# Int8 feed-forward weights made and split inside the attention stage of a cross-attention and feed-forward kernel

## The edit

The codes of one group f are loaded, made floats and split in each block b = f of attention, by GpSimd and ScalarE, and the result is stored to a buffer in device memory (`w_dram`). Stage 3 loads the finished parts from there: high parts and the small W2 parts first, the low parts of the codes behind. Whether any low part is used is gathered along the way and known at the end of attention; the branch stands ahead of the first block, which then runs two passes or three like the others. In stage 3 the transposes of the next h go to banks 0, 0, 1, 1 instead of 0 to 3, one or two places earlier; ScalarE's `begin` of a block's first group stands at the end of the loop body before; three small layernorm operations go from VectorE to GpSimd.

```diff
 # attention, SyncE
+            def load_codes(f):      # codes of W1 and W2 and a row of scales: three loads
...
+            def keep_made(f):
+                sp.wait_ge(code_lo, f + 1)
+                sp.wait_ge(s_lo, f + 1)
+                sp.wait_ge(lo_summed, f + 1)
+                sp.dma_start(one(w_dram, f).rearrange("o p n -> (o p) n").bitcast(F32),
+                             made[:, :].bitcast(F32)).then_inc(made_kept, 16)
...
                 for t in range(3):
                     store_x2(b - 1, t)
+                keep_made(b)
+                load_codes(b + 1)
 # attention, GpSimd
                 norm(b, 1)
+                codes_ready(b)          # waits for codes_in and for the store of block b - 1
+                gather_lo(b - 1, 1 - par)
+                float_scaled(b)         # 128x128
+                float_codes(b)          # 128x896, int32 to float
                 add_bo(b - 1, 0)
                 norm(b, 2)
+                scale_codes(b)          # 128x128
                 add_bo(b - 1, 1)
                 norm(b, 3)
+                lo_codes(b)             # 128x896
                 head.finish_ln(pool, b + 2)
                 add_bo(b - 1, 2)
                 norm(b + 1, 0)
+                lo_scaled(b)            # 128x128
                 add_bo(b - 1, 3)
             def end():
+                gather_lo(LAST, 1)
+                pool.wait_ge(any_lo, NF + 1)
+                nc.gpsimd.partition_all_reduce(lo_all[:, :], lo_any[:, :], P, RMAX).then_inc(all_lo, 1)
...
                 ff_head.on_gpsimd(pool)
                 for t in range(TT):
                     add_bo(LAST, t)
-                for f in range(UNDER):
-                    ff_head.code_lo(pool, f)
 # attention, ScalarE
+            def hi_codes(f):
+                act.wait_ge(codes_in, f * 48 + 48)
+                wait(act, made_kept, f * 16)
+                nc.scalar.activation(made[:, CODE_HI], codes[:, DW:DW + CODES], ACT.Identity,
+                                     bias=minus_zero[:, 0:1]).then_inc(code_hi, 1)
...
                     if g == 0:
                         a_his(b - 1, 1 - par, 3)
+                        hi_codes(b)
                     else:
                         a_his(b, par, g - 1)
+                    if g == 2:
+                        hi_scaled(b)        # 128x128
+                    if g == 3:
+                        sum_lo(b, par)      # 128x896, absolute values summed
 # attention, VectorE
                 for t in range(TT):
-                    if t < UNDER:
-                        ff_head.dequantise(dve, t)
                     project(LAST, t)
-                    if t < UNDER:
-                        ff_head.split_lo(dve, t)
-                        ff_head.peak_of_lo(dve, t)
 # feed-forward: the weights
     def load_w(sp, f):
-        ...
+        sp.dma_start(w[f][:, W_FIRST].bitcast(F32), w_dram[f, :, W_FIRST].bitcast(F32)).then_inc(w_in[f], 16)
+    def load_w_lo(sp, f):
+        sp.dma_start(w[f][:, CODE_LO].bitcast(F32), w_dram[f, :, CODE_LO].bitcast(F32)).then_inc(w_lo_in, 16)
 # feed-forward, first block: dequantise, split_hi, split_lo, code_lo and peak_of_lo taken out
 # feed-forward, the next h
-        TURN_H = {11: 2, 12: 2, 13: 3, 14: 4}
+        TURN_H = {11: 1, 12: 1, 13: 2, 14: 2}
+        BANK_H = (0, 0, 1, 1)
 # feed-forward, ScalarE
+                if exists(b + 1):
+                    begin(b + 1, 0)
 # feed-forward, TensorE
             start()
-            body(0, 0, True)
             pe.wait_ge(lo_known, 1)
             used = pe.value_load(lo_used[0:1, 0:1], min_val=0, max_val=1)
             with pe.If(used != 0):
-                others(True)
+                sequences(True)         # the first block, then as others()
             with pe.Else():
-                others(False)
+                sequences(False)
```

More of the change, by code:

```diff
@@ L46 @@
 DW = DM - NS * P
-CODES = DM + NS * P
-CODE_HI, CODE_LO = slice(0, CODES), slice(CODES, 2 * CODES)
-W2_HI, W2_LO = slice(2 * CODES, 2 * CODES + DW), slice(2 * CODES + DW, 2 * CODES + 2 * DW)
+CODES = NS * P + DM
+CODE_HI = slice(0, CODES)
+W2_HI, W2_LO = slice(CODES, CODES + DW), slice(CODES + DW, CODES + 2 * DW)
+W_FIRST = slice(0, CODES + 2 * DW)
+CODE_LO = slice(CODES + 2 * DW, 2 * CODES + 2 * DW)
 W_ROW = 2 * CODES + 2 * DW
@@ L65 @@
 LAST = BATCH - 1
-AHEAD = 2
-UNDER = AHEAD
-LOADS = 4
+UNDER = 2
 class AttentionHead:
@@ L448, in bank_of, with attention @@
     return ORDER[(what, b if isinstance(b, int) else BATCH // 2)] % 2
-def attention(nc, head, ff_head, x, mask, k_dram, v_dram, x2_dram, w_q, w_o, k_diag, v_diag):
+def attention(nc, head, ff_head, x, mask, k_dram, v_dram, x2_dram, w_q, w_o, k_diag, v_diag, ff_weights, w_dram):
     with ExitStack() as ctx:
@@ L473, in attention @@
         bias = sb("bias", [P, 2, TT, KEYS])
+        q1, q2, s2 = ff_weights
+        codes = sb("codes", [P, DW + CODES], I32)
+        s2_row = sb("s2_row", [P, DW])
+        scaled = sb("scaled", [P, DW])
+        made = sb("made", [P, W_ROW], F32R)
+        lo_sum = sb("lo_sum", [P, 2])
+        minus_zero = sb("minus_zero", [P, 1])
+        lo_any, lo_all, lo_used = ff_head.of_lo
         score = ctx.enter_context(nc.psum_tensor("score", [P, TT, 512], F32))
@@ L486, in attention @@
         exp_done, totalled, inverted, normed = (sem(n) for n in ("exp_done", "totalled", "inverted", "normed"))
+        codes_in, made_kept, zero_set, any_set = (sem(n) for n in ("codes_in", "made_kept", "zero_set", "any_set"))
+        code_f, code_hi, code_lo, lo_summed = (sem(n) for n in ("code_f", "code_hi", "code_lo", "lo_summed"))
+        s_raw, s_f, s_hi, s_lo = (sem(n) for n in ("s_raw", "s_f", "s_hi", "s_lo"))
+        any_lo, all_lo = sem("any_lo"), sem("all_lo")
         block = ctx.enter_context(nc.Block())
@@ L510, in load_x @@
                     head.load_x(sp, b)
+            def load_codes(f):
+                if exists(f):
+                    sp.dma_start(codes[:, 0:DM], one(q2.rearrange("(f p) n -> f p n", p=P), f)
+                                 .rearrange("o p n -> (o p) n")).then_inc(codes_in, 16)
+                    sp.dma_start(codes[:, DM:2 * DM].rearrange("p (k n) -> p k n", n=P),
+                                 one(q1.rearrange("(k p) (f n) -> f p k n", p=P, n=P), f)
+                                 .rearrange("o p k n -> (o p) k n")).then_inc(codes_in, 16)
+                    sp.dma_start(s2_row[:, :], one(s2, f)[:, 0:DW].rearrange("o n -> (o n)").partition_broadcast(P)
+                                 ).then_inc(codes_in, 16)
+            def keep_made(f):
[4 more added lines that the diff above has]
+                             made[:, :].bitcast(F32)).then_inc(made_kept, 16)
             def load_mask(b, par):
@@ L558, in start @@
                 load_v(0, 0)
+                load_codes(0)
             def body(b, par):
@@ L571, in body @@
                     sp.wait_ge(score_full, BATCH * KT)
+                    sp.wait_ge(made_kept, 16 * UNDER)
                     ff_head.on_sync(sp)
@@ L583, in end @@
                     sp.wait_ge(x2_out[t], 16 * BATCH)
+                sp.wait_ge(made_kept, 16 * NF)
             run(sp, start, body, end)
@@ L599, in norm, with float_scaled, scale_codes, float_codes @@
                                             ALU.mult).then_inc(normed, 1)
+            def float_scaled(f):
+                nc.gpsimd.tensor_scalar(scaled[:, :], codes[:, 0:DW], -ZERO_POINT, 0.5,
+                                        ALU.add, ALU.mult).then_inc(s_raw, 1)
+            def scale_codes(f):
+                pool.wait_ge(s_raw, f + 1)
+                nc.gpsimd.tensor_tensor(scaled[:, :], scaled[:, :], s2_row[:, :], ALU.mult).then_inc(s_f, 1)
+            def float_codes(f):
+                nc.gpsimd.tensor_scalar(made[:, CODE_LO].bitcast(F32), codes[:, DW:DW + CODES], -ZERO_POINT, None,
+                                        ALU.add).then_inc(code_f, 1)
+            def lo_codes(f):
+                pool.wait_ge(code_f, f + 1)
+                pool.wait_ge(code_hi, f + 1)
+                nc.gpsimd.tensor_tensor(made[:, CODE_LO], made[:, CODE_LO].bitcast(F32),
+                                        made[:, CODE_HI].bitcast(F32), ALU.subtract).then_inc(code_lo, 1)
+            def lo_scaled(f):
+                pool.wait_ge(s_hi, f + 1)
+                nc.gpsimd.tensor_tensor(made[:, W2_LO], scaled[:, :], made[:, W2_HI].bitcast(F32),
+                                        ALU.subtract).then_inc(s_lo, 1)
+            def codes_ready(f):
+                if exists(f):
+                    pool.wait_ge(codes_in, f * 48 + 48)
+                    wait(pool, made_kept, f * 16)
+            def gather_lo(f, par):
+                if exists(f):
+                    pool.wait_ge(lo_summed, f + 1)
+                    pool.wait_ge(any_lo, f + 1)
+                    nc.gpsimd.tensor_tensor(lo_any[:, :], lo_any[:, :], lo_sum[:, par:par + 1],
```

(144 more changed lines are left out.)

31 lines of the change are left out of this document (2 added, 29 removed).

## What the kernel has to compute

```
x = x + attention(layernorm(x), ctx, mask)        # 16 heads of 32, 77 keys
h = layernorm(x) * gamma + beta
y = silu(h @ W1 + b1)                             # W1: 512 x 2048
out = x + 0.5 * (y @ W2 + b2)                     # W2: 2048 x 512
# W = (codes - 128) * scale, codes int32, one scale per group of 128 rows and column
```

## Where the time went without the edit

| what | value |
|---|---|
| median of 3 runs | 2075.62 us (2073.71 to 2078.22) |
| profiled execution: time, span | 2072.12 us, 2070.3 us |
| busy in the span: PE, DVE, ACT, POOL | 94%, 84%, 65%, 50% |
| TensorE clock, mean | 0.985 of full speed |
| 500 to 700 us (attention), of 200 us: PE, DVE, ACT, POOL | 193.62, 172.75, 136.35, 65.85 us |
| 1400 to 1800 us (feed-forward), of 400 us: PE, DVE, ACT, POOL | 395.78, 358.28, 281.33, 262.72 us |

### One profiled run, no edit

The page is one execution under the profiler, slowest core; times in us unless marked ns, Lnnn a source line. Parts: engine busy times, 40 slices in busy tenths (PEclk is TensorE's granted clock), DMA queues, the critical chain, the costliest instruction groups (busy, mean ns, idle before and its releaser), DMA issues.

```text
span 2070.3 us, 33727 instructions
## 1 busy us (share of the span) xinstructions
PE 1936.6 (94%) x9186; PEld 1549.1 (75%) x9186; DVE 1741.6 (84%) x2567; ACT 1350.6 (65%) x2824; POOL 1025.7 (50%) x793
## 2 busy tenths in 40 slices
PE   6678999999999999788799999999999999999998
PEld 6567888887888888655577777777777777777776
DVE  3478888888888888589689989988899899889988
ACT  3267666666676766355476667667767676777675
POOL 1023333232332323356476667566756666676665
PEclk9889999999999999999999999999999999999999
DMA  9812223322222222341001100110011011101100
GB/s 217 182 45 62 77 78 101 96 84 79 86 81 76 81 76 68 117 132 49 23 19 42 41 22 21 41 41 9 32 42 41 1 41 41 42 0 41 41 21 21
DMA packets 150506, 124.77 MB, mean 60 GB/s; under 512 B 89248, under 2 KB 105888, under 8 KB 150384
## 3 DMA queue, kind: packets, MB, share of 16 engines
q1 hardware_dynamic: 150384, 123.51, 20.7%
HBM read 79.83 MB, written 43.65 MB: 60 GB/s over the span
## 4 chain that ended last, share of the span: by engine, by line
PE 40%; DVE 10%; issue 5%; ACT 2%; POOL 1%; DVEq 0%; ACTq 0%; POOLq 0%
PE g_bank L1589 9%; PE g_bank L1592 8%; PE z_bank L1620 7%; PE z_bank L1623 7%; PE s_bank L1604 6%; DVE y L1490 5%; DVE z_sum L1505 3%; PE g_bank L1565 1%; PE g_bank L1635 1%; ACT y L1396 1%; DVE stats L1084 1%; POOL hT L1325 0%; ACT z_part L1413 0%; DVE mv L1093 0%; PE z_bank L1622 0%
## 5 line engine op out<-in xcount | busy, mean ns | idle before, releaser
L1490 DVE SCALAR_TENSOR_TENSOR y<-g_bank,s_col,y 128x512 f32<-128x512 f32 x768 | 574.9, 749 | 109.6 <-ACT y L1396 78.0
L1333 POOL TENSOR_TENSOR a<-y,a 128x512 fp32r<-128x512 f32 x256 | 331.7, 1296 | 261.4 <-ACT y L1405 261.3
L1589 PE MATMUL g_bank<-hT,w 128*128 128x512 f32 x1024 | 421.1, 411 | 25.1 <-DVE y L1490 10.3
L1592 PE MATMUL g_bank<-hT,w 128*128 128x512 f32 x1024 | 405.1, 396 | 0.0
L598 POOL TENSOR_TENSOR prob<-prob,inv 128x1232 f32<-128x1232 f32 x64 | 144.2, 2253 | 431.7 <-DVE inv L780 431.7
L1505 DVE SCALAR_TENSOR_TENSOR z_sum<-z_bank,s_col,z_sum 128x512 f32<-128x512 f32 x496 | 346.7, 742 | 2.6 <-PE z_bank L1623 2.6
L1345 POOL TENSOR_TENSOR z_sum<-z_sum,z_part 128x512 f32<-128x512 f32 x224 | 291.4, 1301 | 99.2 <-ACT z_part L1413 91.8
L1620 PE MATMUL z_bank<-a,w 128*128 128x512 f32 x768 | 312.0, 406 | 10.6 <-DVE z_sum L1505 9.3
L1623 PE MATMUL z_bank<-a,w 128*128 128x512 f32 x768 | 303.5, 395 | 0.0
L1413 ACT ACTIVATE z_part<-z_bank,s_col 128x512 f32<-128x512 f32 x224 | 154.2, 688 | 221.1 <-PE z_bank L1623 218.9
L1589 PEld LDWEIGHTS g_bank<-hT,w 128*128 128x128 f32 x1024 | 193.1, 189 | 121.3 <-DVE y L1490 60.0
(11 more groups left out here) (104 smaller groups left out, 3081.0 us busy)
## 6 DMA issues: line engine op xcount, KB each, us to landing
x_sb<-in_x SPq DMA_DIRECT2D x16, 1024.0 KB, 5.8
res<-in_x SPq DMA_DIRECT2D x64, 256.0 KB, 2.9
x_kept_dram<-res SPq DMA_DIRECT2D x64, 256.0 KB, 2.0
x<-x_kept_dram SPq DMA_DIRECT2D x16, 1024.0 KB, 5.3
out_x<-x SPq DMA_DIRECT2D x64, 256.0 KB, 2.4
k_kept_dram<-k_out SPq DMA_DIRECT2D x32, 154.0 KB, 6.4
k_diag<-k_kept_dram SPq DMA_DIRECT2D x64, 77.0 KB, 3.5
v_kept_dram<-v_out SPq DMA_DIRECT2D x9, 512.0 KB, 2.7
```

Source lines behind the costliest of these rows:

```text
L1333: nc.gpsimd.tensor_tensor(a[:, f % 2, LO, :], y[:, f % 2, :], a[:, f % 2, HI, :].bitcast(F32), ALU.subtract).then_inc(a_lo, 1)
L1490: nc.vector.scalar_tensor_tensor(out=y[:, f % 2, :], in0=g_bank[k][:, :], scalar=s1_col[:, k, f:f + 1], in1=y[:, f % 2, :], op0=ALU.mult, ...
L1589: nc.tensor.matmul(g_bank[k][:, :], w[f][:, hi], hT[par][:, HI, k, :], start=True, stop=False)
L1592: nc.tensor.matmul(g_bank[k][:, :], w[f][:, hi], hT[par][:, LO, k, :], start=False, stop=True).then_inc(g_full, 1)
```

## Forecast, written ahead of the run

It placed the gain in the first feed-forward block and the price in attention, where TensorE hardly idles: -47 - 4 - 6 + 22 = -35 us, giving 2040 us, range 2010 to 2066.

## Measured

Change in run time: +0.19%.

The changed kernel takes 2079.09 us (median of 16 runs, 2075.83 to 2082.78) against 2075.05 us of the kernel before (16 runs): a ratio of 1.0019, interval 1.0012 to 1.0027. So nothing was won; it is 0.2% slower.

The account below looks back on a forecast made before the run.

Parts of the forecast that it names:

- With ready weights the first feed-forward block falls from 127 us to 70: First feed-forward block: without weight-making, TensorE's third pass and the idle time before the second block, 70 us instead of 127.
- The branch, moved ahead of that block, keeps 5 of its 10 us, the rest hides: 47 us saved in all: Ahead of the first feed-forward block: some 5 of the branch's 10 us hide under the hT chain; about 57 - 10 = 47 saved.
- Attention ends 4 us sooner, even after GpSimd's reduction: End of attention: without dequantise between the last projections it ends perhaps 4 us sooner, even with GpSimd's reduction placed there.
- Small gains in the feed-forward, 6 us: Feed-forward blocks: less VectorE work, earlier banks for h's transposes and ScalarE's earlier begin may give half a microsecond each, 6 us.
- ScalarE's passes cost attention 22 us: Attention: two 128x896 ScalarE passes and a small one ahead of the pT copies cost 1 to 2 us a block, 22 in 16.
- The strongest way to the other side: Attention: if weight store and next codes were 5 us late every block, ScalarE would hold TensorE 80 us; time 2100 us.

## Review

### Why the prediction was wrong

The prediction was 2040 us, 35 less than before; measured were 2079.09. The main cause of the measured outcome is the place of one load in SyncE's order. The load of x for block b+2 was put behind the store of the made weights and the next codes, which wait for ScalarE's last pass of the block; VectorE waited about 3 us for it in each of 13 blocks, and TensorE idled and then ran at half clock. It took back 3.65 us in each block of attention, about 53 us in all. With that load moved ahead of the store, and nothing else changed, the kernel took 2026.16 us, 2.2% below the kernel before. With the load made late in the kernel before, and nothing else changed, that one took 2156.38 us, 4.1% more.

Step by step:

- *With ready weights the first feed-forward block falls from 127 us to 70.* Right in mechanism: 67.0 us, 60.1 less.
- *The branch, moved ahead of that block, keeps 5 of its 10 us, the rest hides: 47 us saved in all.* By these words 57 - 5 = 52 us should have been saved; the sum took off all 10. And the 10 us were read wrongly: some 5.4 of the 9.79 us were TensorE's wait for GpSimd's reduction and the flag made from it, 4.4 the read of the flag and the branch. From the transposes of h to the first product it took 4.1 us before (880.64 to 884.70) and 8.6 after (950.18 to 958.78), so read and branch still cost 4.5, though part of them hid under the hT chain: the branch itself took 7.5 us there instead of 3.3. The wait for the reduction did not hide; it moved to the end of attention.
- *Attention ends 4 us sooner, even after GpSimd's reduction.* Wrong sign. The prediction named the reduction and gave it no price of its own, though what needs GpSimd next stands behind it in its order. It held GpSimd some 13 us and the end of attention 12: with the reduction left out, the tail gave 11.8 us back. The trace of the kernel before had the price: 0.38 us busy between 5.73 and 6.94 us of GpSimd's time marked issue, at the end of the first feed-forward block. What the end of attention gained without the dequantise work, no run shows alone.
- *Small gains in the feed-forward, 6 us.* They came to 10.5. With the transposes of h put back to their banks the block was the same within 0.07 us, so the banks were not the source. What was stays open; a wait of ScalarE at the loop's end, 10.8 us in 5 times before and gone after the change, is a candidate that was not tried alone.
- *ScalarE's passes cost attention 22 us.* The mechanism was right, the size twice too large: 0.70 us a block, 11 us, by a run that cut the two passes from 896 to 128 columns.
- *The strongest way to the other side: store and codes come late, ScalarE stands still and holds TensorE, 80 us in place of the 22.* This is where the prediction failed: its price for attention, 22 us, was ScalarE's passes alone, and its worst case looked only at who waits for the new transfers. These were in time: ScalarE's pass over the codes began at 543.72, right behind the pass before it. It did not look at what stands behind them in the same queue. The load of x was issued about 7 us later in its block and took 7.8 us instead of 5.8. The kernel before had almost 7 us of slack there (issued at 733.41, landed 5.8 us later, read at 746.14). The later issue alone used that slack up. The landing, some 2 us slower behind the store and the codes, and VectorE, which came to the read 1 us sooner in its block, make the 3 us that it waited.

The account by the traces closes: 74 us up to the first feed-forward product are 53 for the order (958.78 against 906.09 with the load first), 11 for the passes (906.09 against 894.74 with short ones), and 10 that are left. In these 10 stand the reduction's 12 and the 4.5 of the branch, less what the end of attention gained, which no run shows alone. Against the 74 us stand 60 and 10 us won.

### What to carry to other kernels

When steps that wait for another engine are put into an engine's issue order, ask what stands behind them: an old load that had slack loses it without being touched. Write down, for each load behind the insertion, when it is issued, lands and is read; here the trace before shows almost 7 us of slack, and an issue 7 us later, behind a store that waits and the loads that follow it, leaves none of it. And price the once-only step too, from where it stood before: a reduction that the profile shows as 0.4 us busy held its engine 13 us in both kernels, and moving it put it where the end of attention waited for it. Idle time marked issue is not the price of the instruction behind it until the rows of the other engines in that time are read.

### What the runs showed of the hardware that was not expected

A short stop costs more than its length. After TensorE had idled 2.6 us with VectorE late, its clock was granted at 0.50 in the two microseconds that followed, and 12 products took 4.09 us instead of 3.02; after 5.26 us of idle time, in the kernel before with the late load, it stood at 0.50 as well. Over 11 blocks the mean of those products was 432 ns instead of 402, about 1.4 us a block on top of 2.1 us of idle time. With the load of x first the granted clock was 1.00 through the same blocks, against 0.96 in the changed kernel.

A 1 MB load took 7.9 us instead of 5.8 (medians in attention) when it was issued behind a 1 MB store and 0.5 MB of codes; issued ahead of them it took 6.3, and issued late in the kernel without them 5.7. "DMA: Bandwidth & Descriptors" of the Trainium skill, section "Issuing engines are not separate DMA queues", says that the transfers of all issuing engines run on the same 16 DMA engines; the trace shows the share of those 16 at 1.01 and 1.02 in 535 to 547 us, where around the load of the kernel before it was 0.96 in 733 to 739 us and 0.32 in the 6 us behind. No run here tried another issuing engine.

TensorE's compare-and-branch on the flag took 3.34 us before and 7.48 us after the change, in the same test at another place of the program; why the second is longer stays open. A reduction of one column over the partitions held GpSimd for 13.1 us before (1001.1 to 1014.2) and 12.9 after (919.6 to 932.5), with 0.38 us of it shown as busy. Each of the two idle stretches around it begins with a row MODIFY_POOL_CONFIG in GpSimd's instruction queue, at 1001.1 and 1007.2 before, at 919.5 and 925.6 after.
